# A float32 mixture kernel: where the first pair's result is split, and the order of operand loads and stores

## What was changed

The first pair's y0 is no longer split and stored in parts. Only the plain y0 is stored and loaded; its high parts are made by ScalarE, and the low parts of element 0 by VectorE and of element 1 by GpSimd, at the start of the adapters. In chunks 8 to 11 the up steps carry the loads (with two x pieces in chunk 8), and the operand stores follow behind the chunk's last load, in its down projection. Each x piece has its own semaphore; the sums of y0 and the clip move by some steps. At the end of the last chunk the adapters' weights and biases are loaded in another order, and the four reads of the parts are gone.

```diff
@@ sync engine @@
+            down_weights(4 * NCHUNK)
+            down_weights(4 * NCHUNK + 1)
             for ci in range(NCHUNK, CS):
                 first, ops = aop_at(ci, 0), QC * PROD
                 for k in range(ops):
                     load_operand(first + RING + k)
-                    if k in (1, 3):
-                        down_weights(4 * ci + k // 2)
-                    if k + 3 >= AHEAD:
-                        store_operand(first + 3 + k)
+                    if AHEAD <= k + 3 < ops:
                         pieces_after(first + 3 + k)
-                    if k + 3 == ops - 1:
+                    if ci == NCHUNK and k in (6, 11):
+                        x_piece(k // 11)
+                    if k == ops - 4:
                         down_weights(4 * ci + 2)
-                        break
-                    if ci == NCHUNK and k in (2, 4, 6, 8):
-                        x_piece(k // 2 - 1)
-                    if ci == NCHUNK + 1 and k in (2, 4, 6, 8):
-                        y0_piece(k // 2 - 1)
-                    if ci in (NCHUNK + 2, NCHUNK + 3) and k in (2, 4, 6, 8):
-                        y0_split_piece(4 * (ci - NCHUNK - 2) + k // 2 - 1)
-                for k in range(ops - 3, ops):
-                    load_operand(first + RING + k)
                 down_weights(4 * ci + 3)
-                if ci + 1 < CS:
-                    for n in range(first + ops, first + ops + AHEAD):
-                        store_operand(n)
-                        pieces_after(n)
+                if ci == NCHUNK:
+                    for k in (2, 3):
+                        x_piece(k)
+                for k in range(AHEAD, ops):
+                    store_operand(first + k)
+                if ci == NCHUNK + 3:
+                    continue
+                for k in range(AHEAD):
+                    store_operand(first + ops + k)
+                    pieces_after(first + ops + k)
+                    if ci == NCHUNK + 1 and k > 0:
+                        y0_piece(k - 1)
+                down_weights(4 * ci + 4)
+                down_weights(4 * ci + 5)
...
                 at_ = r - last_up - RING
-                if at_ in (3, 6):
-                    split_rows(0, at_ // 3 - 1)
-                if at_ == 9:
+                if at_ == 5:
                     unit_down(0)
-                if at_ == 12:
+                if 9 <= at_ < 9 + B:
+                    b = at_ - 9
+                    sp.wait_ge(aop_used, last_up + LAYER_STEPS[1].index((P7, 1)) + 1)
+                    sp.dma_start(bup0[:, b, :], bup_all[bass.ds(ex[b], 1)].to_broadcast([P, V])).then_inc(t_bup0, 16)
+                if at_ == 15:
                     unit_up(0)
-                if at_ == 15:
-                    split_rows(1, 0)
-                if at_ == 18:
-                    sp.wait_ge(aop_used, last_up + LAYER_STEPS[1].index((P7, 1)) + 1)
-                    for b in range(B):
-                        sp.dma_start(bup0[:, b, :], bup_all[bass.ds(ex[b], 1)].to_broadcast([P, V])).then_inc(t_bup0, 16)
-            split_rows(1, 1)
+                if at_ == 19:
+                    unit_down(1)
             sp.wait_ge(s_spill, 16 * 4)
             sp.wait_ge(aop_used, dop_at(NCH - 1, 9) + 1)
             sp.dma_start(res[:, 0, :, :], y0_dram[:, 0]).then_inc(s_y0in[0], 16)
-            unit_down(1)
@@ TensorE, t_down_mm @@
-                        if m == 0 and u < 2:
-                            pe.wait_ge(s_yTin[u], 32)
+                        if m == 0 and u == 0:
+                            pe.wait_ge(t_y0lo0, k + 1)
                         elif m == 0 and u < B:
-                            pe.wait_ge(t_y0lo, (u - 2) * DT + (k + 1))
+                            pe.wait_ge(t_y0lo, (u - 1) * DT + (k + 1))
@@ ScalarE @@
-                    if ci in (NCHUNK + 1, NCHUNK + 2) and d < 2:
-                        first_pair_y0_hi(ci - NCHUNK - 1, d)
...
             def y0_hi(b):
                 for d in range(DT):
-                    act.wait_ge(y0_done, DT * (b - 1) + d + 1)
+                    if b < 2:
+                        act.wait_ge(s_y0in[b], 16)
+                    else:
+                        act.wait_ge(y0_done, DT * (b - 1) + d + 1)
                     nc.scalar.copy(yT[b][:, 0, d, :], res[:, b, d, :]).then_inc(t_y0hi, 1)
...
+            y0_hi(0)
+            y0_hi(1)
             for s in range(14):
@@ VectorE @@
-                    if ci == NCHUNK:
-                        (y0_add, y0_clip)[d // 4](d % 4 // 2, d % 2)
-                    if ci in (NCHUNK + 1, NCHUNK + 2) and 1 <= d <= 2:
-                        first_pair_y0_lo(ci - NCHUNK - 1, d - 1)
+                    if ci == NCHUNK and d in Y0_ADD_AT:      # Y0_ADD_AT = 2, 3, 5, 6
+                        y0_add(*divmod(Y0_ADD_AT.index(d), 2))
+                    if ci == NCHUNK + 1 and d < 4:
+                        y0_clip(*divmod(d, 2))
...
             def y0_rows(b):
                 dve.wait_ge(t_bup0, 16 * B)
-                if b >= 2:
-                    dve.wait_ge(t_y0lo, (b - 1) * DT)
                 dve.wait_ge(t_rows_full, (b + 1) * DT)
                 for i in range(DT):
+                    dve.wait_ge(*((t_y0lo, (b - 1) * DT + i + 1) if b else (t_y0lo0, i + 1)))
                     nc.vector.tensor_tensor(res[:, b, i, :], UP[i], bup0[:, b, :], ALU.add).then_inc(t_res_done, 1)
...
             down_product_add(NCH - 1, 6)
+            for d in range(DT):
+                dve.wait_ge(t_y0hi, d + 1)
+                nc.vector.tensor_tensor(yT[0][:, 1, d, :], res[:, 0, d, :], f(yT[0][:, 0, d, :]), ALU.subtract).then_inc(t_y0lo0, 1)
             y0_rows(0)
@@ GpSimd @@
-            for b in range(2, B):
+            for b in range(1, B):
                 for d in range(DT):
-                    pool.wait_ge(t_y0hi, (b - 2) * DT + d + 1)
+                    pool.wait_ge(t_y0hi, b * DT + d + 1)
                     nc.gpsimd.tensor_tensor(yT[b][:, 1, d, :], res[:, b, d, :], f(yT[b][:, 0, d, :]), ALU.subtract).then_inc(t_y0lo, 1)
```

More of the change, by code:

```diff
@@ L192, in build @@
         x_late = at("x_late", 112, [P, DT, S])
-        y0_hl = at("y0_hl", 72, [P, 2, DT, S], F32R)
         yT = [at(f"yT{b}", 16 * b, [P, 2, DT, S], F32R) for b in range(B)]
@@ L234, in build @@
         y0_dram = nc.dram_tensor("y0_spill", (P, 2, DT, S), F32).ap()
-        y0_split = nc.dram_tensor("y0_split", (2, P, 2, DT, S), F32).ap()
         up_ops = nc.dram_tensor("up_operands", (AOP, P, 4 * P), F32).ap()
@@ L327, in build @@
         d_evac = sem("down_bank_added")
-        s_xs = sem("x_of_first_pair_landed")
+        s_xs = [sem(f"x_of_first_pair_landed_{i}") for i in range(4)]
         s_xlate = sem("x_of_second_pair_landed")
@@ L333, in build @@
         s_y0in = [sem(f"y0_landed_{i}") for i in range(2)]
[L334 to L337, removed]
         x_added = sem("x_of_second_pair_added")
@@ L348, in build @@
         t_y0lo = sem("y0_lo_done")
+        t_y0lo0 = sem("y0_lo_done_by_vector")
         t_yhi = sem("y_hi_done")
@@ L449, in build @@
         DOWN = QC
+        Y0_ADD_AT = 2, 3, 5, 6
         SECOND_PAIR_SUM = {(0, 5): P7, (1, 5): P5, (DOWN, 1): P6, (DOWN, 4): P4}
@@ L591, in x_piece @@
                     sp.wait_ge(aop_used, used_after(NCHUNK - 1, 1, P6))
-                sp.dma_start(xs[:, k // 2, k % 2 * 2:k % 2 * 2 + 2, :], xin[k // 2, :, k % 2 * 2:k % 2 * 2 + 2, :]).then_inc(s_xs, 16)
+                sp.dma_start(xs[:, k // 2, k % 2 * 2:k % 2 * 2 + 2, :], xin[k // 2, :, k % 2 * 2:k % 2 * 2 + 2, :]).then_inc(s_xs[k], 16)
             def y0_piece(k):
@@ L598, in y0_piece @@
                              xs[:, k // 2, k % 2 * 2:k % 2 * 2 + 2, :]).then_inc(s_spill, 16)
[L600 to L604, removed]
             for n in range(LOADED, LOADED + AHEAD):
@@ L612, in _ @@
                     load_operand(first + RING + k)
-                    if k in (1, 3):
-                        down_weights(4 * ci + k // 2)
-                    if k + 3 >= AHEAD:
-                        store_operand(first + 3 + k)
+                    if AHEAD <= k + 3 < ops:
                         pieces_after(first + 3 + k)
-                    if k + 3 == ops - 1:
+                    if ci == NCHUNK and k in (6, 11):
+                        x_piece(k // 11)
+                    if k == ops - 4:
                         down_weights(4 * ci + 2)
-                        break
-                    if ci == NCHUNK and k in (2, 4, 6, 8):
-                        x_piece(k // 2 - 1)
-                    if ci == NCHUNK + 1 and k in (2, 4, 6, 8):
-                        y0_piece(k // 2 - 1)
-                    if ci in (NCHUNK + 2, NCHUNK + 3) and k in (2, 4, 6, 8):
-                        y0_split_piece(4 * (ci - NCHUNK - 2) + k // 2 - 1)
-                for k in range(ops - 3, ops):
-                    load_operand(first + RING + k)
-                down_weights(4 * ci + 3)
-                if ci + 1 < CS:
```

(11 more changed lines are left out.)

## What the kernel has to compute

```python
q, k, v = x @ Wq, x @ Wk, x @ Wv
attn = softmax(q @ k.T * V ** -0.5)
a = (attn @ v) @ Wp + bp
cms = gelu(a @ cW1 + cb1) @ cW2 + cb2 + one_hot(target)
mod = gelu(concat([a, cms]) @ mW1 + mb1) @ mW2 + mb2
y0 = clip(x + cms + mod, 0, 1)
for layer in 3 adapters:            # Wd 512x256, Wu 256x512 of the element's expert
    h = gelu(y @ Wd[e] + bd[e])
    y = layernorm(y + h @ Wu[e] + bu[e]) * gamma[e] + beta[e]
```

## The kernel as it stood

| | before |
|---|---|
| median of 3 runs | 1207.1 us (1205.18 to 1208.35) |
| the profiled execution's own time | 1204.43 us |
| its span | 1202.7 us |
| TensorE (PE) busy | 1172.8 us, 98% |
| VectorE (DVE) busy | 763.3 us, 63% |
| ScalarE (ACT) busy | 533.2 us, 44% |
| GpSimd (POOL) busy | 161.2 us, 13% |
| bytes moved | 250.73 MB, mean 208 GB/s |
| moved from 990 to 1040 us | 17.54 MB, mean 351 GB/s |
| granted TensorE clock | 0.996 |

### Its profile

One profiled execution on the slowest core, in us unless ns is written; L12 is line 12 of the kernel. 1 busy time (PEld: TensorE's weight loads), 2 busy tenths in 40 slices (PEclk: granted clock), 3 DMA queues, 4 the chain that ended last, 5 costly groups with the idle time before them and its releaser, 6 DMA issues.

```text
span 1202.7 us, 15558 instructions
## 1 busy us (share of the span) xinstructions
PE 1172.8 (98%) x5280; PEld 964.8 (80%) x5280; DVE 763.3 (63%) x1351; ACT 533.2 (44%) x964; POOL 161.2 (13%) x146
## 2 busy tenths in 40 slices
PE   9999999999999999999999899999999999899997
PEld 7888878888887888888877677788888887778886
DVE  5444485866678665656566576575464636678785
ACT  5434443663544425252534543433131313247886
POOL 1332230000000000000000000000000000349981
PEclk9999999999999999999999999999999999999999
DMA  6764453456554545455896856836767679846644
GB/s 237 273 207 160 172 174 117 132 173 239 207 205 143 207 169 181 170 181 171 312 335 257 336 174 242 306 88 193 228 193 229 192 194 352 275 140 215 220 162 175
DMA packets 112438, 250.73 MB, mean 208 GB/s; under 512 B 13269, under 2 KB 13269, under 8 KB 108519
## 3 DMA queue, kind: packets, MB, share of 16 engines
q1 hardware_dynamic: 112358, 249.73, 61.0%
HBM read 154.25 MB, written 95.43 MB: 208 GB/s over the span
## 4 chain that ended last, share of the span: by engine, by line
PE 87%; DMA 5%; DVE 4%; ACT 1%; issue 1%; SPq 1%; POOL 0%; POOLq 0%; DVEq 0%; ACTq 0%
PE psum L731 84%; DMA ring<-up_operands 3%; PE psum L991 2%; DMA res<-y_spill 1%; DMA ring<-down_operands 1%; PE psum L782 1%; DVE c_op L1586 1%; PE psum L765 1%; DVE a_op L1399 1%; DMA prep<-wdu_dram 0%; DVE res L1676 0%; DVE sm L1810 0%; PE psum L778 0%; DVE ring L1476 0%; DVE z L1804 0%
## 5 line engine op out<-in xcount | busy, mean ns | idle before, releaser
L731 PE MATMUL psum<-a_op,ring 128*128 128x512 f32 x1344 | 320.3, 390 | 12.9 <-DMA ring<-up_operands 12.6
L731 PEld LDWEIGHTS psum<-a_op,ring 128*128 128x128 f32 x1344 | 251.0, 188 | 70.7 <-issue 16.4
L731 PE MATMUL psum<-g_hl,w_hl 128*128 128x512 f32 x1152 | 263.7, 389 | 0.4 <-DVE w_hl L1537 0.4
L731 PEld LDWEIGHTS psum<-g_hl,w_hl 128*128 128x128 f32 x1152 | 216.1, 188 | 46.1 <-DVE w_hl L1537 0.8
L731 PE MATMUL psum<-c_op,ring 128*128 128x512 f32 x672 | 163.4, 390 | 0.4 <-DVE c_op L1586 0.3
L731 PEld LDWEIGHTS psum<-c_op,ring 128*128 128x128 f32 x672 | 125.8, 188 | 28.1 <-DVE c_op L1586 1.8
L1146 ACT ACTIVATE g<-g,sm 128x512 f32<-128x512 f32 x96 | 69.5, 724 | 144.4 <-DVE g L1524 73.8
L1544 DVE TENSOR_TENSOR g_hl<-g,g_hl 128x512 fp32r<-128x512 f32 x96 | 66.2, 689 | 56.9 <-ACT g_hl L1169 56.1
L1126 ACT CAST ring<-asum 128x256 fp32r<-128x256 f32 x96 | 38.5, 404 | 104.1 <-PE psum L731 76.0
L1169 ACT CAST g_hl<-g 128x512 fp32r<-128x512 f32 x96 | 58.5, 618 | 58.2 <-PE psum L731 58.2
L731 PE MATMUL psum<-dg,ring 128*128 128x512 f32 x336 | 79.6, 396 | 4.1 <-DMA ring<-down_operands 4.0
(11 more groups left out here) (149 smaller groups left out, 1592.1 us busy)
## 6 DMA issues: line engine op xcount, KB each, us to landing
up_operands<-ring SPq DMA_DIRECT2D x168, 256.0 KB, 2.8
ring<-up_operands SPq DMA_DIRECT2D x168, 256.0 KB, 3.1
wdu_split<-prep SPq DMA_DIRECT2D x36, 512.0 KB, 2.9
down_operands<-stage SPq DMA_DIRECT2D x56, 256.0 KB, 6.4
ring<-down_operands SPq DMA_DIRECT2D x56, 256.0 KB, 3.0
rawp<-up_w_dram SPq DMA_DIRECT2D x24, 512.0 KB, 4.3
wraw<-dn_w_dram SPq DMA_DIRECT2D x48, 256.0 KB, 3.4
wd<-wdu_split SPq DMA_DIRECT2D x12, 1024.0 KB, 8.6
```

The lines of the kernel that those rows point to most:

```text
L731: ins = nc.tensor.matmul(ps, lw(el), rw(er), start=first and i == 0, stop=last and i == 2, skip_group_check=skip)
```

## Measured

Run time went down by 1.5%.

The changed kernel takes 1188.88 us, the median of four runs (1187.06 to 1190.5), against 1207.62 us for the kernel before beside it. The ratio is 0.9848, with a 95% interval of 0.9828 to 0.9868: 18.7 us, or 1.5%, faster. The profiled execution's span went from 1202.7 to 1185.3 us.

A forecast was written before the change was run, and what follows sets the result against it. TensorE, busy 98% of the span, was taken to bound the kernel, with only its idle time to win. 1207.1 - 11 - 3 + 2 gave 1195.1 us; predicted 1195, between 1188 and 1202.

The forecast's parts named there:

- The loads, -11 us: Loop over the second pair's first down projections: of 12.6 us of TensorE waits for loaded weight operands, 11 are won.
- six operands' time, 8.2 us: Same loop: a ring of six gives a load about 8.2 us before it is needed; one landed after 8.07 us.
- What crowds the loads: Same loop: each load shares the DMA engines with a 256 KB store of the same pace; stores move behind the last load.
- The queue's own waits: Same loop: the issue of a store, 0.66 us, stood ahead of a late load in the same queue.
- The end of the last chunk, -3 us: At the end, four 1 MB reads of split y0 disappear where TensorE waited 4.0 us for down operands; 3 us won.
- The 1.1 us wait for y_spill: At the end: this TensorE wait stays, since its load is released by the same step as before.
- What is added, +2 us: Behind the y_spill load: VectorE's four subtractions cost TensorE about 1 us, GpSimd's four about 1 us in the second unit.
- The way to the other side: Stores late for 12 staging slots: some 3 us stall in each of four chunks, layers' start loses 6; 1213 us; slower 0.05.

## Afterwards

### Why the prediction came out right, and which terms were off

**The main cause.** The gain is the end of TensorE's waits for loaded up operands in chunks 8 to 11. Their four up stages took 92.5 us before and 76.2 us after, 16.4 us of the 17.4 us by which the profiled span shrank. With only the order of the loads and stores changed, and y0's parts still stored and loaded, the kernel took 1189.2 us against 1188.9 us for the whole change, so the order alone carries practically all of it. Leaving the parts out, with the order as it was, took 1196.9 us: it frees only the chunks 10 and 11, where the parts were stored, and on top of the new order it adds at most some 2 us, which the ratios (0.9848 and 0.9865, with intervals that overlap) don't settle: at the end of the last chunk it takes 6.6 us away, of which the adapters give 4.0 back.

**What bounds the kernel.** The prediction said TensorE, and that only its idle time could be won. That held but for 1.6 us of a lowered clock (below): its matmuls are the same, and each of the four stages went to 19.04 us with no idle time.

**The loads, -11 us.** The mechanism was right and the size low: the measured part is -15.8 us. Two things were missed. First, idle rows of 12.6 us understate the loss, since some of a wait is booked as matmul time: the a_op matmuls were busy 320.3 us before and 316.8 us after. Second, some waits were expected to stay in the first chunk with its two x pieces; none did. One step of the reasoning was off too. The prediction gave a load six operands' time, 8.2 us, and had one landing after 8.07. But a load is issued only when the operand in its buffer has been used, so five others are left before it is needed: 5 x 1.36 = 6.8 us. With 8.2 us that load would have been in time; with 6.8 it is 1.3 us late for a TensorE that doesn't wait, and the longest wait was 1.5 us. Loads that landed after 2.8 us in the median left no wait, those after 6.9 us did.

**What crowds the loads.** The prediction named the operand stores beside the loads, and took the parts' pieces as a further help. Naming the stores as the cause was too narrow. With the stores put back beside the loads, but no pieces of the first pair in chunks 9 to 11, those three stages still took 19.04 us each, and the kernel 1189.8 us. With the kernel before and its 2 MB of pieces a chunk moved away and its stores left where they were, it took 1192.3 us; with the stores moved and the pieces left, 1195.5 us. Either alone brings most of the gain. What costs is the sum: 9.2 MB were issued in a stage of 19 us, 482 GB/s, and the engines moved about 410. At 330 to 372 GB/s the loss in the same stage of other kernels is 0 to 1.1 us. So the plateau in the rates, not the kind of neighbour, was what to read. The Trainium skill, "DMA: Bandwidth & Descriptors", section "Where 436 GB/s comes from", puts the ceiling of the ports between the DMA engines and SBUF at 435.2 GB/s; the slices of the plateau, 398 to 430 GB/s, lie just under it. The same section says that for transfers between HBM and SBUF, as these are, a limit of about 358 GB/s on the HBM side binds; the plateau lies above that, so here the measurement decides.

**The queue's own waits.** The prediction also noted a store's 0.66 us issue ahead of a late load. The kernel whose queue still waited for its stores, with no pieces beside them, lost 0.9 us in one stage and nothing in the next. That bounds this effect in those two chunks to under a microsecond; in the chunks with pieces it wasn't separated from the traffic.

**The end of the last chunk, -3 us.** Measured -6.6 us from the last a_op group to the first transpose. The 4.0 us wait for down operands is 0.3 us, as expected of taking 4 MB out of that stretch, so this part of the term was low by 0.7. A second part was put at nothing: the clock behind the wait. These are the down product before TensorE's long wait and the one after it in the kernel before, and the windows view of the second (the granted clock is the third number from the end):

```profile
1013.41 4.38 PE L731 MATMUL psum<-dg,ring 128*128 128x512 f32 x18 [0.17 <-DMA ring<-down_operands]
...
1025.57 5.98 PE L731 MATMUL psum<-dg,ring 128*128 128x512 f32 x18 [3.25 <-DMA ring<-down_operands]
```

```profile
1025.57:1031.55 5.98, 5.98 (x18) 4.45 (x18) 2.42 (x3) 0.00 (x0) 0.00 (x0) 0.71 1.00 409
```

Behind 3.25 us without work the granted clock was 0.50 from 1027 to 1029 us, the level of 1.2 GHz, and the same 18 matmuls took 1.6 us longer. In the kernel after, nothing here waits over 0.4 us, and from 1002 to 1011 us the clock is 1.00. So the wait cost its own time and 1.6 us more. With the parts still read and only the order changed, both stay (a wait of 3.8 us, and 5.97 us for 18 matmuls at a clock of 0.71), and the stretch took 29.7 us against 29.0 before and 22.4 after. All four kernels measured that read the parts took 28.6 to 29.7 us here, and all four that don't 22.1 to 24.4. Those four also load the adapters' weights and biases in the new order, which was not tried without the other.

The 1.1 us wait for y_spill, which was to stay, isn't seen after, but the runs don't make this a result: in the three other kernels without the parts it was 1.2, 0.5 and none, and in the three with them 0.3, 0.3 and 0.4. The loads of y_spill landed after 5.5 us in the median, where the one before took 11.5; but TensorE also reached it sooner, without the 3.25 us wait in front of it.

**What is added, +2 us.** Measured +4.0 us from the first transpose to the end, a term twice its forecast. TensorE waits 1.0 us more before the first unit's product, as forecast. The rest came another way than the forecast had it: mainly not from the products waiting for GpSimd's low parts, but from VectorE. In the kernel before, GpSimd's subtractions met the second four clips (4.72 us against 1.42 for the first four). After, they start earlier and meet the first four clips (5.80 us) and two low parts of h (3.48 us and not 1.29), while the second four clips take 1.42: some 3.3 us more of VectorE in all. The first up product starts 16.6 us after the first transpose (14.5 before) and the third unit 26.2 us after it (22.4 before). With the low parts of element 1 on VectorE the first clips took 1.43 us again, but the next ones 4.72, and the ratio to the kernel before stayed at 0.985. That the clips are held up beside GpSimd is shown; what that costs the kernel isn't, as that kernel's third unit also ran into a lowered clock (0.50 for some 2 us, behind waits of 1.35 and 0.60 us), which took 1.6 us of what it could have won.

**The sum.** 1195 us was forecast within 1188 to 1202, and 1188.9 was measured, near the low edge: the two gains were low by 4.8 and 3.6 us, and the cost by 2.0 us. That the forecast held in spite of this is in part luck: two of the misses point one way and the third the other.

**The way to the other side** was that bunched stores would come late for the twelve staging slots. Nothing of it appeared: the up stages run without a wait, and the down projections between them take 21.8 us, as before.

### What to carry to other kernels

Where loads come late, add up everything that is issued in the stage, divide by the time that the stage would take without waits, and compare it with the rate of the plateau in the trace: here 482 GB/s asked of 410 cost 4.4 us in a stage, 372 cost about 1, and 344 or less nothing. The loss begins below the plateau: in chunk 10 the first slices move next to nothing, and the later ones run at the plateau. Once the sum is well under the plateau it matters little which transfer moved: the first cure brought 11 or 14 us and both together 17. Count the lead of a prefetch from the moment at which its buffer comes free: a ring of six gives five operands' time. Measure a loss by the length of the stage, since idle rows can leave out a quarter of it, and look at the granted clock behind each long wait: 3.25 us of waiting cost 1.6 us more.

### What the runs showed of the hardware

GpSimd's subtractions hold VectorE up or not by the form of VectorE's operation. Four `TENSOR_SCALAR` clips of 128x512 in SBUF took 1.42 us with GpSimd quiet and 4.72 to 5.80 us beside its subtractions, before the change as after it; two `TENSOR_TENSOR` with both inputs in SBUF took 1.29 and 3.48 us; four additions with one input in PSUM took 2.48 us either way, as the kernel before shows. Ahead of GpSimd's subtractions its additions took 2.48 us and its clips 1.42; these rows of its timeline are the clips ahead of them, and the additions and clips beside them:

```profile
1037.09 1.42 DVE L1676 TENSOR_SCALAR res<-res 128x512 f32<-128x512 f32 x4
...
1042.53 2.48 DVE L1775 TENSOR_TENSOR res<-psum,bup 128x512 f32<-128x512 f32 x4
1044.92 4.72 DVE L1676 TENSOR_SCALAR res<-res 128x512 f32<-128x512 f32 x4
```

The Trainium skill, "SBUF — State Buffer", section "Who interferes with whom", says that VectorE and GpSimd share one pair of ports, that the later of the two is blocked when VectorE's operation uses both pairs, as `tensor_scalar` can, and that an operation with two inputs in SBUF contends with GpSimd's reads, but not one with a single SBUF input. The trace agrees on the two `TENSOR_TENSOR` forms (1.29 to 3.48 us, and 2.48 us either way). It agrees on the clips (1.42 to 4.72 us) if they used both pairs, which no row shows.

TensorE's granted clock fell behind some waits and not behind others. In the kernel before, it was 0.50 for some 2 us behind the 3.25 us wait at the end of the last chunk, and 1.00 in all four up stages with their waits of up to 1.5 us. At the start of the adapters, waits of 1.29 and 0.60 us were followed by 1.00 in the changed kernel, and waits of 1.35 and 0.60 us by 0.50 with the low parts of element 1 on VectorE. What decides it stays open.

With the DMA engines full, every transfer is late alike: in chunk 10 of the kernel before, loads and stores of 256 and 512 KB all landed after 6.5 to 7.3 us in the median, and the loads after 2.8 us when the engines had room. In these rows the load that TensorE needs next has no precedence over a store that nobody waits for.
